# First routed tile started in the last turn, and self-attention probabilities divided before their transposes with the value bias folded into the output bias

## The diff under test

Two things are done.

1. The first half of the scores (turns 0 to 3) is transposed at the start of the last turn, its places are picked and its rows gathered within that turn; its norm, its transposes and the first of the 16 results (with bias and rotation) stand in that turn too. After the turn the 15 other results follow, first those of tile 0 and then those of tile 1, with the second tile's picking and gather between them. Chunks, biases and norm weights are loaded earlier, and the memory is laid out anew.
2. VectorE divides the probabilities (128x1024) ahead of their transposes. The weighting then has the values as the stationary side and gives the outputs already transposed, so that `turn_outputs`, the division of the outputs and the value bias per turn are gone. ScalarE copies the values without bias. Once, in the prologue, 4 matmuls of bv with Wo and one addition put the value bias into the output bias.

```diff
             def turn_self_probs(d, j):
-                pe.wait_ge(sa_exp.sem, sa_exp.at(d, j + 1))
+                pe.wait_ge(sa_norm.sem, sa_norm.at(d, j + 1))
...
             def weigh_self_values(d, j):
...
-                for h in range(HP):
-                    for b in range(2):
-                        mm = pe.matmul(bank[j][64 * b:64 * b + 64, h * T:(h + 1) * T], pa_t[:, j, h, b * T:(b + 1) * T],
-                                       va[:, j, b, h * T:(h + 1) * T], start=True, stop=True)
+                for b in range(2):
+                    for h in range(HP):
+                        mm = pe.matmul(bank[j][64 * (h % 2):64 * (h % 2) + 64, h // 2 * P + b * T:h // 2 * P + (b + 1) * T],
+                                       va[:, j, b, h * T:(h + 1) * T], pa_t[:, j, h, b * T:(b + 1) * T], start=True, stop=True)
                 mm.then_inc(pva.sem, 1)
-
-            def turn_outputs(d, j):
-                pe.wait_ge(oa_norm.sem, oa_norm.at(d, j + 1))
-                for c in range(4):
-                    mm = pe.transpose(bank[2 + j][:, c * P:(c + 1) * P], oa[:, j, c * P:(c + 1) * P], ident)
-                mm.then_inc(oa_tr.sem, 1)
...
+            def routed_columns(p):
+                c, n = ORDER[p]
+                slot = SLOT[c % RING]
+                pe.wait_ge(r_landed[slot], 16 * (c // RING + 1))
+                pe.wait_ge(fh_cop.sem, fh_cop.at(0, n + 1))
+                if p >= 4:
+                    pe.wait_ge(fq_bias.sem, fq_bias.at(0, p + 1 - 4))
+                for k in range(KD):
+                    mm = pe.matmul(bank[4 + p % 4][:], ft[n][:, k, :], ring[:, slot, k, :], start=(k == 0), stop=(k == KD - 1))
+                mm.then_inc(fq_mm.sem, 1)
+
             def turn(d, u, ahead):
 
+                if d == LAST:
+                    turn_scores(0)
                 key_columns(d, u)
+                if d == LAST:
+                    spread_places(0)
...
+                if d == LAST:
+                    turn_rows(0, 0)
+                    routed_columns(0)
                 turn_self_probs(d, 0)
...
                     weigh_values(d + 1, 4)
-                turn_outputs(d, 0)
-                turn_outputs(d, 1)
                 if ahead >= 1:
                     turn_probs(d + 1, 5, 5)
...
             pe.wait_ge(folded_dve, 2)
+            for k in range(KD):
+                mm = pe.matmul(bank[1][:], bv[:, k * P:(k + 1) * P], w_a_o[:, k, :], start=(k == 0), stop=(k == KD - 1))
+            mm.then_inc(folded, 1)
             fold(2, (2, 3, 0, 1), (2,), (0, 1))
...
+            routed_columns(1)
+            turn_scores(1)
+            routed_columns(2)
+            spread_places(1)
+            for p in (3, 4, 5):
+                routed_columns(p)
+            turn_rows(1, 1)
+            HEADS = {6: (0,), 7: (1,), 8: (2, 3), 9: (4, 5), 10: (6,), 11: (7,), 12: (8,), 13: (9,), 14: (10,), 15: (11,)}
+            for p in range(6, len(ORDER)):
+                routed_columns(p)
+                for q in HEADS[p]:
+                    turn_heads(q)
```

ScalarE and VectorE within a turn:

```diff
+                if d == LAST:
+                    act.wait_ge(s_pick, PICKS + 3)
+                    nc.scalar.activation(small[:, 62:63], eps, ACT.Sqrt)
+                    act.wait_ge(s_sel[0], 16)
+                    root_mean_square(0, 0)
+                    nc.scalar.activation(small[:, 63:64], eps, ACT.Exp)
...
+                copy_values(d, 0)
...
+                copy_values(d, 1)
...
+                for j in range(PT):
+                    act.wait_ge(pva.sem, pva.at(d, j + 1))
+                    nc.scalar.copy(oa_t[u][:, j].rearrange("p k n -> p (k n)"), bank[j][:]).then_inc(oa_cop.sem, 1)
+                if ahead >= 1:
                     copy_outputs(d + 1, 1 - u, 4)
-                for j in range(PT):
-                    act.wait_ge(oa_tr.sem, oa_tr.at(d, j + 1))
-                    nc.scalar.copy(oa_t[u][:, j].rearrange("p k n -> p (k n)"), bank[2 + j][:]).then_inc(oa_cop.sem, 1)
...
+            def divide_self(d, j):
+                dve.wait_ge(sa_rec.sem, sa_rec.at(d, j + 1))
+                rows = pa[:, j].rearrange("p h b t -> p (h b) t")
+                nc.vector.tensor_tensor(rows, rows, rec_a[:, j].unsqueeze(2).to_broadcast([P, 2 * HP, T]), ALU.mult).then_inc(sa_norm.sem, 1)
...
+                if d == LAST:
+                    dve.wait_ge(s_sel[0], 16)
+                    norm_rows(0, 0)
                 for j in range(PT):
-                    add_value_bias(d, j)
-                sum_self(d, 0)
-                if ahead >= 1:
-                    for s in (8, 9):
-                        mask_scores(d + 1, s)
-                sum_self(d, 1)
-                if ahead >= 1:
-                    for s in (8, 9):
-                        divide_probs(d + 1, s)
+                    sum_self(d, j)
+                    divide_self(d, j)
+                if ahead >= 1:
+                    attend(d + 1, 4)
...
-                for j in range(PT):
-                    dve.wait_ge(sa_rec.sem, sa_rec.at(d, j + 1))
-                    dve.wait_ge(pva.sem, pva.at(d, j + 1))
-                    nc.vector.tensor_tensor(oa[:, j].rearrange("p (n d) -> p n d", d=AHD), bank[j][:].rearrange("p (n d) -> p n d", d=AHD),
-                                            rec_a[:, j].unsqueeze(2).to_broadcast([P, AH, AHD]), ALU.mult).then_inc(oa_norm.sem, 1)
```

More of the change, by code:

```diff
@@ L190, in block_kernel @@
         ar.next = at
-        spread = ar.take(PAIRS, 2 * KEEP)
+        spread = ar.take(PAIRS // SN, 2 * KEEP)
         ar.next = at + D
+        held_experts = ar.next
         b_exp = ar.take(PT, D)
@@ L241, in block_kernel @@
         ring = ar.take(RING, KD, D)
-        fq = ar.take(SN, FQKV)
-        fq_t = ar.take(FH, S)
+        fq, sel, fh, ft, fcos, fsin = ([None, None] for _ in range(6))
+        at = ar.next
+        fq[0] = ar.take(FQKV)
+        sel[0] = ar.take(2 * D)
+        fh[0] = ar.take(D)
+        ln1 = ar.take(D)
+        fjunk = ar.take(D)
+        assert ar.next <= last_outputs
+        ar.next = at
+        act_t = ar.take(NIN, S)
+        ar.next = last_outputs
+        fq[1] = ar.take(FQKV)
         fk_t = ar.take(FKV, S)
[L245 to L248, removed]
         fh_t = ar.take(KD, S)
-        x1 = ar.take(SN, D)
-        frope = ar.take(SN, 256)
-        fcos = ar.take(2, D)
-        fsin = ar.take(2, D)
+        assert ar.next <= held_probs
+        ar.next = last_outputs
+        e_g = ar.take(2, S)
+        r_g = ar.take(2, S)
+        ar.next = held_probs
+        fbias_q = ar.take(6, 512)
+        assert ar.next <= held_values
+        ar.next = held_values
+        x1 = ar.take(SN, D)
+        fh[1] = ar.take(D)
+        ln2 = ar.take(D)
+        assert ar.next <= first
+        ar.next = first
+        fbias_v = ar.take(2, 512)
+        frope = ar.take(SN, 256)
+        small = ar.take(64)
+        fcos[0] = ar.take(D)
+        fsin[0] = ar.take(D)
+        ft[0] = ar.take(KD, P)
+        assert ar.next <= held_self
+        ar.next = held_self
+        fcos[1] = ar.take(D)
+        fsin[1] = ar.take(D)
+        ft[1] = ar.take(KD, P)
         fp = ar.take(4, P + S)
@@ L256, in block_kernel @@
         f_top, f_neg, f_sum, f_rec = (ar.take(4, SN) for _ in range(4))
[L257 to L260, removed]
         pre = ar.take(SN, D)
[L262 to L268, removed]
+        assert ar.next <= held_experts - D
+        ar.next = held_experts
+        sel[1] = ar.take(2 * D)
+        fq_t = ar.take(FH, S)
+        fo_t = ar.take(FH, S)
         bank = [ctx.enter_context(nc.psum_tensor(f"bank{i}", [P, 512], F32)) for i in range(8)]
@@ L415, in block_kernel @@
         PICKS = 7
+        HALF = PAIRS // SN
+        SLOT = (5, 2, 1, 3, 0, 4)
+        ORDER = [(c, 0) for c in range(6)] + [(c, 1) for c in range(6)] + [(c, n) for c in (6, 7) for n in range(SN)]
+        LAST = TURNS - 1
         block = ctx.enter_context(nc.Block())
@@ L884, in _ @@
             turn(TURNS - 1, 1, 0)
[L888 to L900, removed]
@@ L911, in turn_heads @@
                 for h in range(4):
-                    mm = pe.transpose(bank[use % 4][:, h * P:(h + 1) * P], fq[:, n, c * 512 + h * P:c * 512 + (h + 1) * P], ident)
+                    mm = pe.transpose(bank[q % 4][:, h * P:(h + 1) * P], fq[n][:, c * 512 + h * P:c * 512 + (h + 1) * P], ident)
                 mm.then_inc(fq_tr.sem, 1)
[L916 to L938, removed]
+            routed_columns(1)
@@ L982, in _ @@
                     c = NQKV + h // 4
-                    pe.wait_ge(r_landed[c % RING], 16 * (c // RING + 1))
-                    mm = pe.matmul(bank[6 + n][:], fo_t[:, h, n * P:(n + 1) * P], ring[:, c % RING, h % 4, :], start=(h == 0), stop=(h == FH - 1))
+                    pe.wait_ge(r_landed[SLOT[c % RING]], 16 * (c // RING + 1))
+                    mm = pe.matmul(bank[6 + n][:], fo_t[:, h, n * P:(n + 1) * P], ring[:, SLOT[c % RING], h % 4, :], start=(h == 0), stop=(h == FH - 1))
```

(90 more changed lines are left out.)

238 lines of the change are left out of this document (110 added, 128 removed).

## The computation

```python
# self-attention ("_L0_attn_ref"), S = 64 tokens, causal
q, k, v = x @ Wq.T + bq, x @ Wk.T + bk, x @ Wv.T + bv
probs = softmax(mask(q @ k.T / sqrt(32)), axis=-1)
y = (probs @ v) @ Wo.T + bo
x = x + y

# one expert per sequence, then the routed layer ("_L0_ffn_ref")
hidden = x @ Wg[id] + bg[id]
scores = hidden @ w_router
idx = sort(top_k(scores, 8))                  # per sequence
sel = hidden[b, idx]                          # 256 rows = 2 tiles of 128
h = rms_norm(sel, ln1)
q, kk, v = rope(h @ wq + bq), rope(h @ wk + bk), h @ wv + bv
x1 = sel + causal_attention_over_all_256_rows(q, kk, v) @ wo
h2 = rms_norm(x1, ln2)
processed = x1 + (silu(h2 @ w_gate) * (h2 @ w_up)) @ w_down
hidden[b, idx] = gate * processed + (1 - gate) * sel      # gate = sigmoid(score)
out = x + hidden
```

## Where the time went without the edit

| what | value |
|---|---|
| median of 3 runs | 955.74 us |
| profiled execution, its own time | 955.48 us |
| span of that execution | 953.7 us |
| granted TensorE clock, mean | 0.982 |
| TensorE matmul (PE) busy | 907.1 us (95%) |
| VectorE (DVE) busy | 557.5 us (58%) |
| ScalarE (ACT) busy | 393.3 us (41%) |
| GpSimd (POOL) busy | 306.7 us (32%) |
| PE in the chain that ended last | 78% of the span |

### One profiled run, no edit

How to read it: one execution, slowest core, us unless ns; L and a number is a source line. 1 busy time by engine, 2 the same in 40 slices (tenths; PEclk the granted TensorE clock), 3 DMA queues, 4 the chain that set the end, 5 groups by cost and what they waited for, 6 DMA issues and landing times.

```text
span 953.7 us, 15856 instructions
## 1 busy us (share of the span) xinstructions
PE 907.1 (95%) x5242; PEld 560.7 (59%) x5242; DVE 557.5 (58%) x1372; ACT 393.3 (41%) x1424; POOL 306.7 (32%) x325
## 2 busy tenths in 40 slices
PE   7999999989999999999999999999984998999996
PEld 3444444566666577576666666765742445748862
DVE  6698843437559368468376484593533765506950
ACT  3888854434535435345345444443221015702100
POOL 6400056463553663564554536611102000000000
PEclk9999999979999999999999999999996999999999
DMA  6655351226146246265362462451936432033210
GB/s 208 179 187 209 125 197 46 76 80 210 57 154 211 87 165 204 79 211 152 123 216 86 152 213 56 158 197 51 317 159 222 168 132 89 2 111 151 109 71 22
DMA packets 48541, 134.54 MB, mean 141 GB/s; under 512 B 16011, under 2 KB 16107, under 8 KB 41058
## 3 DMA queue, kind: packets, MB, share of 16 engines
q1 hardware_dynamic: 33010, 103.66, 31.4%
q0 software_dynamic: 12576, 23.64, 8.5%
q10 hardware_dynamic: 2880, 6.29, 2.0%
HBM read 128.75 MB, written 21.55 MB: 158 GB/s over the span
## 4 chain that ended last, share of the span: by engine, by line
PE 78%; DVE 2%; ACT 2%; issue 1%; DMA 1%; POOL 1%; POOLq 0%; ACTq 0%; DVEq 0%
PE bank L703 6%; PE bank L731 6%; PE bank L933 6%; PE bank L774 6%; PE bank L998 6%; PE bank L712 6%; PE bank L759 6%; PE bank L676 5%; PE bank L687 5%; PE bank L665 5%; PE bank L639 3%; PE bank L722 3%; PE bank L984 3%; PE bank L1020 3%; PE bank L653 2%; PE bank L746 2%
## 5 line engine op out<-in xcount | busy, mean ns | idle before, releaser
L602 PE MATMUL bank<-arena 128*128 128x512 f32 x256 | 114.7, 602 | 6.8 <-DMA arena<-in_w_qkv 6.8
L1121 ACT ACTIVATE arena<-arena 128x320 f32<-128x320 f32 x128 | 70.9, 557 | 99.9 <-DVE arena L1475 99.9
L1743 POOL DMA_INDIRECT arena<-kv_new,arena x80 | 80.0, 1000 | 27.3 <-issue 25.5
L602 PEld LDWEIGHTS bank<-arena 128*128 128x128 f32 x256 | 48.2, 193 | 63.0 <-issue 62.4
L1475 DVE CUSTOM_DVE_ANT_0 arena<-bank,arena 128x320 f32<-128x320 f32 x128 | 57.7, 489 | 41.9 <-PE bank L665 28.8
L1743 POOL DMA_INDIRECT arena<-in_cache,arena x64 | 66.1, 1033 | 29.4 <-issue 15.7
L1127 ACT COPY arena<-bank 128x384 f32<-128x384 f32 x128 | 59.9, 481 | 37.9 <-PE bank L687 37.7
L1849 POOL DMA_INDIRECT out<-arena x2 | 2.0, 1007 | 217.0 <-DVE arena L1734 217.0
L1800 POOL TENSOR_TENSOR arena<-arena 128x512 f32<-128x512 f32 x16 | 25.4, 1585 | 128.6 <-DVE arena L1540 128.6
L1782 POOL TENSOR_SCALAR arena<-arena 128x320 f32<-128x320 f32 x32 | 45.2, 1413 | 58.9 <-DVE arena L1475 55.7
L1485 DVE TENSOR_SCALAR arena<-arena 128x320 f32<-128x320 f32 x128 | 59.8, 467 | 4.5
(11 more groups left out here) (191 smaller groups left out, 1660.6 us busy)
## 6 DMA issues: line engine op xcount, KB each, us to landing
arena<-in_w_exp SPq DMA_DIRECT2D x32, 1024.0 KB, 8.4
xh_rows<-arena SPq DMA_DIRECT2D x16, 512.0 KB, 2.6
arena<-in_f_qkv SPq DMA_DIRECT2D x8, 1024.0 KB, 9.1
arena<-in_w_main SPq DMA_DIRECT2D x10, 512.0 KB
arena<-in_x_t ACTq DMA_DIRECT2D x16, 256.0 KB, 2.6
kv_new<-arena SPq DMA_DIRECT2D x16, 256.0 KB, 2.1
q_turned<-arena SPq DMA_DIRECT2D x16, 256.0 KB, 2.3
arena<-q_turned SPq DMA_DIRECT2D x16, 256.0 KB, 2.9
```

Of the source, the lines that this page charges most:

```text
L602: mm = pe.matmul(bank[2 * u + part][:], x_in[:, u, k, :], w_qkv[:, k, 512 * part:512 * part + 512], start=(k == 0), stop=(k == KD - 1))
L1121: nc.scalar.activation(cols, cols, ACT.Exp, bias=neg_c[:, s % 4:s % 4 + 1], scale=-1.0, accum_out=sum_c[:, s % 4:s % 4 + 1]).then_inc(expe ...
L1743: return pool.indirect_dma_start(out=dst, out_offset=None, in_=table, in_offset=bass.IndirectOffsetOnAxis(ap=idx, axis=0), bounds_check=to ...
```

## On the chip

The edit saved 1.7% of the run time.

The changed kernel takes 939.46 us (median of 4 runs, 937.80 to 940.81) beside 955.83 us before in the same job, 16.4 us less: ratio 0.983, 95% interval 0.982 to 0.985. The prediction was 936 us with a range of 930 to 943; it had 19.5 us less, so the forecast gain was 3 us too large.

The account below looks back on a forecast made before the run. The prediction took TensorE to bound both the dense turns and the routed part, standing still between the last turn and the routed columns. 955.7 less 18 for the routed part and 1.5 for the dense turns gave about 936 us, range 930 to 943.

Parts of the forecast that it names:

- The waits that are filled: After the last turn, PE's waits for scores, picked places and normed rows, 14.1 us, are filled by results 1 to 5.
- the low clock behind them: Routed columns start at a low clock after the long wait: 48 matmul instructions take 23.07 us, so 2 us come back.
- what tile 1's rows leave open: Routed part, after the last turn: 1 us taken off the gain for what these rows leave open.
- The first result (result 0) in the last turn: Its 8 instructions, 3.5 us, move to where PE waits 2.6 us for copies of the probabilities; about 3 us gained.
- The routed part together: Filled waits, clock recovery and the moved result, less 1 us for tile 1's rows: about 18 us less.
- The self-attention part: Dense turns: 9.6 us of output transposes go, 4.5 us come back, the bias fold adds 3.5 us; net 1 to 2 less.
- The prediction's way to end slower: Last turn: tile 0's late gather costs 20 us, new waits and the fold 4 more; about 960 us; slower: 0.04.

Follow-up runs that it names:

- The routed part alone: The changed kernel with outputs divided and transposed and value bias added per turn as before, no prologue fold: 936.12 us, ratio 0.980; again 937.34 us, ratio 0.981.

## Looking back

### Why the prediction was right, and which term was mis-sized

The main cause of the 16.4 us: TensorE no longer stands still between the last turn and the routed columns, because the results of tile 0 run in the waits for tile 1's scores, places and gather. With the same early loads, gathers and first result, but tile 1's work put ahead of results 1 to 5, the kernel took 952.6 us, 13.1 us more, and the waits were back: 2.7, 2.0 and 7.8 us, where the kernel before had 2.7, 2.1 and 9.3. The stage from the end of the last expert to the routed scores shrank from 80.8 to 59.7 us; 3.5 us of that is the first result, which moved into the last turn.

- **The waits that are filled, 14.1 us, and the low clock behind them, 2 us.** Right. With tile 1's work first, 12.4 us of waits and a granted clock of 0.50 returned, and in the changed kernel the clock stays at its upper level, 2.4 GHz, behind the last turn, where it had fallen to 1.2 GHz. Of the 1 us taken off for what tile 1's rows leave open, 0.7 us were measured. The Trainium skill, "TensorE: Matmul & The Clock Gate", Part 1, has these two states in its table and calls the throttled one the default that activity releases; the trace agrees, with its 0.50 and 1.00.
- **The first result (result 0) in the last turn, about 3 us.** Right. Moved behind the turn it cost 3.0 us (942.5 us). It lies beside VectorE's norm, sums and divisions, which hold the turn: without it PE waits 2.0 and 1.4 us for the divisions, and the turn was no shorter (46.2 us beside 45.5). Part of that was the clock, since the weighting behind those waits took 3.36 us instead of 2.08.
- **The routed part together, 18 us.** Right in size: alone it measured 18.8 us less the first time (936.1 beside 954.9) and 17.3 us the second (937.3 beside 954.7).
- **Earlier loads as a cause of their own** were not in the sum, and rightly: VectorE's 5.7 us wait for a norm weight before the change did not hold PE, whose 48 instructions ran on beside it without a gap, and with all loads early but the waits unfilled, together with the first result in the turn, only 2.3 us of gain were left.
- **The self-attention part, 1.5 us less: this term was mis-sized.** It was 9.6 us of transposes that go, half of it given back, and 3.5 us for the fold of the value bias into the output bias. The fold measured 3.6 us. But the transposes filled only 0.93 us in a dense turn, though their row counts 1.09 us busy, as it overlaps with its neighbours, and 0.41 us of that came back as a wait for ScalarE's copy of the windowed attention's weighted values. The turn period fell from 66.2 to 65.8 us, which made 2.3 to 2.4 us from turn 0 to the last turn, where the sum had 5.1 us for eight turns. So the fold eats the gain of the dense turns: alone the part measured 0.9 us less, ratio 0.9991 with an interval that holds 1, and the forecast 1.5 us as well. In the trace of that kernel the last turn is 2.6 us shorter than before, at a granted clock of 1.00 instead of 0.70; whether the part does this or chance is open, with one trace of each.
- **What was missing in the sum:** beside the early tile that part does not give but takes. The routed part alone was 2.1 to 3.3 us shorter than the full change by the medians (1.9 to 3.0 us by the ratios), and the full change without the fold 5.3 us shorter (934.2 us; 4.8 us by the ratios). One share is the fold: 3.0 to 3.2 us on TensorE's path by the traces, more than the 2.0 to 2.5 us that the dense turns win. Long executions set beside long ones show just that: spans of 938.1 us for the full change and 937.2 and 937.5 us for the routed part alone, with last turns of 47.6, 47.5 and 47.4 us. The other share is how often an execution is long: of nine of the full change eight took 938.5 to 940.8 us and one 937.8, of eight of the routed part alone three took 939.0 to 939.4 us and five 935.1 to 936.2. At least in part it is the granted clock of the last turn. In the full change's profiled 939.9 us result 0 took 5.40 us, at a granted clock of 0.69, in its 937.8 us 3.71 us. Why this falls oftener on the one kernel than on the other was not settled; the only traces of the routed part alone are of long executions.

The prediction's way to end slower, with the gather of tile 0 holding up the self-attention for 20 us, came to little: ScalarE did stand 6.5 us for the gather, but the last turn came out only 1.4 us longer than before, in the longer traced execution 3.5 us. VectorE stood 2.2 us for the first norm weight and PE 1.2 us for the first chunk. Both had been issued behind 4 MB of expert matrices; from 695 to 700 us the DMA share was 0.99 at 409 GB/s. The Trainium skill, "DMA: Bandwidth & Descriptors", Specifications, puts the ceiling of the fabric at 435 GB/s; this stretch came to 94% of that. Issuing the two loads earlier took both waits away and gave 1.4 us by the medians, with intervals that overlap, so no gain is shown: the turn's rows then came behind the norm weight, the gather was issued later, and ScalarE's table switch and copies became the wait, 2.2 us of PE.

### What to carry to other kernels

When a stage starts with a chain of small dependent steps (scores, picks, a gather, a norm), split its input and bring the first part forward so far that its large matmuls stand ready when the chain of the second part begins: they fill its waits, and here the clock did not fall behind them either. Price an instruction that is taken away by the gap it fills on the timeline of its engine, not by busy time, and look at what it was covering. And weigh a fold "paid once" against the turns that earn it back: here the dense turns won 2.0 to 2.5 us and the fold cost 3.0 to 3.6.

### What the runs showed of the hardware that was not expected

- The same kernel lost 1.7 us or not at one place, from one execution to the next: result 0 took 3.71 us (granted clock 1.00 from 695 to 700 us) behind waits of 1.7 and 1.2 us, and 5.40 us (0.69 in that stretch) behind waits of 1.6 and 1.7 us. The length of the waits does not explain it: with the self-attention part put back it took 5.40 us behind waits of 0.9 and 1.0 us, and with the fold left out 3.68 us behind one of 2.1 us. Executions of the routed part alone lay at 935.1 to 936.2 us or at 939.0 to 939.4 us and nothing between.
- With the DMA engines full (share 1.02 from 680 to 705 us), a chunk of 1 MB took 15.3 us from issue to use, where the four chunks of the routed output projection, of the same size, landed in 4.9 us (median).
- A switch of ScalarE's table and back, sqrt and then exp, costs twice 1.28 us within the turn. The Trainium skill, "ScalarE activation tables: per-element evaluation and per-set limits", What a function is on this engine, has 1283 ns for one; the trace agrees.
